# Loads of constant rows, operand pads and transposed maxima placed elsewhere in a differential-attention block

## The edit

The constant rows of groups 2 to 4 are issued in the first block, ahead of the spreads, and each late group has a semaphore of its own. One part of the late groups' key spreads is issued in the first block too. ScalarE takes the second half's first parts ahead of two of its spreads. In runs of 4 steps the transposed maxima stand at step 2 (before, 3), VectorE's pads at steps 0 and 1 (before, 1 and 3), and two side works at step 0 (before, 2). VectorE takes two of GpSimd's 24 pads, in run 5.

```diff
--- before.py
+++ after.py
@@ -45,7 +45,7 @@
 B_ROW = M_ROW + 3 * 4
 SPREAD = 16 * len(TERM_Q)
 CHUNKS = ((0, 2), (2, GROUPS))
-FIRST_ROWS_LOADED = 2
+FIRST_ROWS_LOADED, SECOND_ROWS_LOADED = 2, 5
 
 
 H = 16
@@ -110,7 +110,7 @@
     const_step.next(0)
 
 
-def phase_a1(nc, a, x_all, k, rows_q, rows_k, rq, rk_all, rk, v1, t32, const_step, exps_done, small_loaded, loaded_rows, queries_spread, keys_spread):
+def phase_a1(nc, a, x_all, k, rows_q, rows_k, rq, rk_all, rk, v1, t32, const_step, exps_done, small_loaded, loaded_rows, later_rows, queries_spread, keys_spread):
 
 
     S = NB // FT
@@ -166,6 +166,8 @@
                 sp.dma_start(rk[M_ROW:, n], a["rk_rows"]).then_inc(loaded_rows, 16)
             sp.dma_start(rq[M_ROW:], a["rq_rows"]).then_inc(loaded_rows, 16)
             sp.dma_start(x_all[:], a["x_own"]).then_inc(small_loaded, 16)
+            for n in range(FIRST_ROWS_LOADED, SECOND_ROWS_LOADED):
+                sp.dma_start(rk[M_ROW:, n], a["rk_rows"]).then_inc(later_rows[n], 16)
 
             sp.wait_ge(k_first.sem, 1)
             spread_part(sp, rk_all, rows_k, TERM_K, 0, 0, FT * P, 0, keys_spread[0])
@@ -173,6 +175,7 @@
             spread_part(sp, rk_all, rows_k, TERM_K, 1, 0, FT * P, 0, keys_spread[0])
             sp.wait_ge(k_third.sem, 1)
             spread_part(sp, rk_all, rows_k, TERM_K, 2, 0, FT * P, 0, keys_spread[0])
+            spread_part(sp, rk_all, rows_k, TERM_K, 0, 1, FT * P, 0, keys_spread[1])
 
         @block.vector
         def _(dve):
@@ -285,12 +288,12 @@
             second_of_queries(0)
             act.wait_ge(q_first.sem, 1)
             spread_part(act, rq, rows_q, TERM_Q, 0, 0, OH, 0, queries_spread[0])
+            first_of_keys(1)
+            first_of_queries(1)
             act.wait_ge(q_second.sem, 1)
             spread_part(act, rq, rows_q, TERM_Q, 1, 0, OH, 0, queries_spread[0])
             act.wait_ge(q_third.sem, 1)
             spread_part(act, rq, rows_q, TERM_Q, 2, 0, OH, 0, queries_spread[0])
-            first_of_keys(1)
-            first_of_queries(1)
             second_of_keys(1)
             second_of_queries(1)
             act.wait_ge(q_second.sem, 2)
@@ -667,7 +670,7 @@
         pool.wait_ge(self.m_ready.sem, self.m_ready.at(it, half + 1))
 
 
-def phase_first(nc, a, ps, t32, rows_q, rows_k, rq, rk_all, rk, v1, o_all, k, small, second, const_step, exps_done, small_loaded, loaded_rows, queries_spread, keys_spread):
+def phase_first(nc, a, ps, t32, rows_q, rows_k, rq, rk_all, rk, v1, o_all, k, small, second, const_step, exps_done, small_loaded, loaded_rows, later_rows, queries_spread, keys_spread):
 
 
     with ExitStack() as ctx:
@@ -693,7 +696,6 @@
         ready = sem("ready")
         scaled = sem("scaled", 2)
         large_loaded = sem("large_loaded")
-        later_rows = ctx.enter_context(nc.semaphore("a2_later_rows"))
         bias_step = sem("bias_step", 5)
         bias_moved = ctx.enter_context(nc.semaphore("a2_bias_moved"))
         vector_padded = sem("vector_padded", 2)
@@ -718,7 +720,7 @@
             here = []
             if g == -1:
                 return [("max", 0, u) for u in range(4)] + [("max", 1, 0), ("max", 1, 1), ("rows", 0, 0), ("max", 1, 2), ("max", 1, 3)]
-            if g + 1 < RUNS and at == (4 if blocks_of(g) == NB else 3):
+            if g + 1 < RUNS and at == (4 if blocks_of(g) == NB else 2):
                 here.append(("rows", g + 1, 0))
             if g + 2 < RUNS:
                 each = blocks_of(g + 2) // blocks_of(g)
@@ -738,11 +740,14 @@
                 pe.wait_ge(vector_padded.sem, 3 if g == 0 else 2 * g + 3)
                 pe.wait_ge(scalar_padded.sem, 2 * g + 1)
             else:
-                pe.wait_ge(pool_padded.sem, 3 * (g - GROUPS + 1))
+                n = group_of(g)
+                pe.wait_ge(pool_padded.sem, 2 * (n + 1) if n < 2 else 3 * n + 1)
+                if n < 2:
+                    pe.wait_ge(vector_padded.sem, 18 + n)
                 pe.wait_ge(scalar_padded.sem, 2 * GROUPS - 1 + g - GROUPS + 1)
 
-        POOL_PADS = [(p, hh) for p in range(GROUPS, RUNS) for hh in range(3)]
-        PADS_DONE = [0, 0, 0, 1, 2, 3, 4, 6, 9, 12, 15, 18, 21, 24, 24, 24]
+        POOL_PADS = [(p, hh) for p in range(GROUPS, RUNS) for hh in range(2 if p < GROUPS + 2 else 3)]
+        PADS_DONE = [0, 0, 0, 1, 2, 3, 4, 6, 9, 12, 15, 18, 21, 22, 22, 22]
 
         def wait_rows_turned(engine, g):
             if g < GROUPS:
@@ -795,12 +800,12 @@
 
         @block.sync
         def _(sp):
-            for part in range(3):
+            for part in (1, 2):
                 spread_part(sp, rk_all, rows_k, TERM_K, part, 1, FT * P, 0, keys_spread[1])
             for part in range(3):
                 spread_part(sp, rq, rows_q, TERM_Q, part, 1, P, 0, queries_spread[1])
-            for n in range(FIRST_ROWS_LOADED, GROUPS):
-                sp.dma_start(rk[M_ROW:, n], a["rk_rows"]).then_inc(later_rows, 16)
+            for n in range(SECOND_ROWS_LOADED, GROUPS):
+                sp.dma_start(rk[M_ROW:, n], a["rk_rows"]).then_inc(later_rows[n], 16)
             for chunk in range(len(CHUNKS)):
                 for part in range(3):
                     spread_part(sp, rk_all, rows_k, TERM_K, part, chunk, FT * P, 1, keys_spread[2 + chunk])
@@ -822,8 +827,8 @@
                 if u == 0:
                     if g == 0:
                         pe.wait_ge(loaded_rows, 16 * (FIRST_ROWS_LOADED + 1))
-                    if g == FIRST_ROWS_LOADED:
-                        pe.wait_ge(later_rows, 16 * (GROUPS - FIRST_ROWS_LOADED))
+                    if FIRST_ROWS_LOADED <= g < GROUPS:
+                        pe.wait_ge(later_rows[g], 16)
                     pe.wait_ge(queries_spread[spread_of(g)], SPREAD)
                     wait_padded(pe, g)
                 if i >= ITEM_SLOTS:
@@ -893,13 +898,13 @@
 
             def side(g, at):
                 now = lambda s: g >= GROUPS and (g - GROUPS) * NB + at == s
-                if (g, at) == (2, 2):
+                if (g, at) == (2, 0):
                     pe.wait_ge(const_step.sem, 11)
                     pe.wait_ge(rows_added.sem, 3)
                     nc.tensor.matmul(bank[:, 0:E], k["wpT"][0:PROJ, :], k["simnT"][0:PROJ, :], start=True, stop=True)
                     nc.tensor.matmul(bank[:, E:2 * E], k["bp_column"][0:PROJ, :].broadcast_to([PROJ, P]), k["simnT"][0:PROJ, :],
                                      start=True, stop=True).then_inc(folded.sem, 1)
-                if (g, at) == (5, 2):
+                if (g, at) == (5, 0):
                     pe.wait_ge(folded_taken.sem, 2)
                     pe.wait_ge(o_copied.sem, 4)
                     pe.wait_ge(rows_added.sem, 6)
@@ -1132,8 +1137,10 @@
                 for at in range(blocks_of(g)):
                     for one in items_at(g, at):
                         item(*one)
-                    if g + 3 < GROUPS and at in (1, 3):
-                        pad(g + 3, at // 2)
+                    if g + 3 < GROUPS and at in (0, 1):
+                        pad(g + 3, at)
+                    if g == 5 and at in (0, 1):
+                        pad(GROUPS + at, 2)
                     side(g, at)
             dve.wait_ge(second.m_step.sem, second.m_step.at(0, 2))
 
@@ -1570,11 +1577,12 @@
         keys_spread = [ctx_a.enter_context(nc.semaphore(f"keys_spread{c}")) for c in range(2 * len(CHUNKS))]
         const_step = Count(ctx_a.enter_context(nc.semaphore("const_step")), 11)
         exps_done = Count(ctx_a.enter_context(nc.semaphore("exps_done")), 4)
+        later_rows = [ctx_a.enter_context(nc.semaphore(f"later_rows{n}")) for n in range(GROUPS)]
         loaded_rows = ctx_a.enter_context(nc.semaphore("loaded_rows"))
         small_loaded = ctx_a.enter_context(nc.semaphore("small_loaded"))
-        phase_a1(nc, a, x_all, k, rows_q, rows_k, rq, rk_all, rk, v1, t32, const_step, exps_done, small_loaded, loaded_rows, queries_spread, keys_spread)
+        phase_a1(nc, a, x_all, k, rows_q, rows_k, rq, rk_all, rk, v1, t32, const_step, exps_done, small_loaded, loaded_rows, later_rows, queries_spread, keys_spread)
         ps = ctx.enter_context(nc.psum_tensor("ps", [P, 8, 512], F32))
-        phase_first(nc, a, ps, t32, rows_q, rows_k, rq, rk_all, rk, v1, o_all, k, small, second, const_step, exps_done, small_loaded, loaded_rows, queries_spread, keys_spread)
+        phase_first(nc, a, ps, t32, rows_q, rows_k, rq, rk_all, rk, v1, o_all, k, small, second, const_step, exps_done, small_loaded, loaded_rows, later_rows, queries_spread, keys_spread)
         ctx_a.close()
         phase_second(nc, ps, x_all, k, small, second, out)
```

## The program it belongs to

```python
def _L0_attn_a_ref(x, w_attn, w_proj, ...):        # H, hd = 16, 4
    q, k, v = jnp.split(x @ w_attn, 3, axis=-1)
    q = q.reshape(B, T, 2 * H, hd).transpose(0, 2, 1, 3)
    k = k.reshape(B, T, 2 * H, hd).transpose(0, 2, 1, 3)
    v = v.reshape(B, T, H, 2 * hd).transpose(0, 2, 1, 3)
    q = q * hd ** (-0.5)
    att = jnp.einsum('bhtd,bhsd->bhts', q, k) * (1.0 / math.sqrt(hd))
    att = softmax(where(causal, att, -inf))
    att = att.reshape(B, H, 2, T, T)
    att = att[:, :, 0] - lambda_full * att[:, :, 1]
    out = jnp.einsum('bhts,bhsd->bhtd', att, v)
    out = out * rsqrt(mean(out * out, -1) + EPS) * gamma * (1.0 - LAMBDA_INIT)
    return out.transpose(0, 2, 1, 3).reshape(B, T, C) @ w_proj
x = x + attn_a(layernorm(x)); x = x + ffn(layernorm(x)); x = x + attn_b(layernorm(x)); x = x + ffn(layernorm(x))
```

## The kernel as it stood

| | |
|---|---|
| median of 3 runs | 337.8 us (336.77 to 339.15) |
| profiled execution, its own time | 339.18 us |
| profiled execution, span of the slowest core (core 1) | 337.0 us |
| spans of the other cores | 330.1 to 333.8 us |
| busy on core 1: PE, DVE, ACT, POOL | 268.7, 271.2, 162.2, 217.7 us |
| granted TensorE clock of core 1, mean | 0.908 |

### Its profile

The page is one execution under the profiler, slowest core; times in us unless marked ns, Lnnn a source line. Parts: engine busy times, 40 slices in busy tenths (PEclk is TensorE's granted clock), DMA queues, the critical chain, the costliest instruction groups (busy, mean ns, idle before and its releaser), DMA issues.

```text
span 337.0 us, 6766 instructions; the slowest of 8 cores (330.1 to 337.0 us)
## 1 busy us (share of the span) xinstructions
PE 268.7 (80%) x2720; PEld 203.2 (60%) x2720; DVE 271.2 (80%) x393; ACT 162.2 (48%) x288; POOL 217.7 (65%) x168
## 2 busy tenths in 40 slices
PE   0844088787969999984788899999698987989983
PEld 0611044443645665543687777877687887888871
DVE  2765086889758986579699999999999999999922
ACT  2343054653457775625665564345345544445512
POOL 2002014558594861039999999976899999999700
PEclk9985576999869999995879999999999999999995
DMA  7526948000000000000000000000000000000000
GB/s 161 137 59 114 181 78 286 4 2 2 4 3 3 3 2 2 2 2 0 0 3 1 2 0 2 0 2 0 1 2 0 2 1 2 0 2 0 10 0 8
DMA packets 6222, 9.12 MB, mean 27 GB/s; under 512 B 3056, under 2 KB 5008, under 8 KB 5808
## 3 DMA queue, kind: packets, MB, share of 16 engines
q1 hardware_dynamic: 5616, 7.96, 10.6%
q10 hardware_dynamic: 576, 0.74, 0.9%
HBM read 6.57 MB, written 0.13 MB: 20 GB/s over the span
## 4 chain that ended last, share of the span: by engine, by line
DVE 26%; PE 17%; issue 10%; ACT 2%; DVEq 0%; POOL 0%; POOLq 0%
PE ps L1413 13%; DVE b_ev_ring L1272 13%; DVE b_p_ring L1223 11%; PE ps L616 2%; ACT b_p_ring L1366 1%; PE ps L1430 1%; PE ps L617 1%; PE ps L576 0%; DVE s_bn L476 0%; PE ps L511 0%; DVE s_g L555 0%; DVE b_low L662 0%; DVE b_m L661 0%; DVE s_oh L429 0%; DVE x_all L581 0%
## 5 line engine op out<-in xcount | busy, mean ns | idle before, releaser
L1314 POOL TENSOR_TENSOR b_p_ring<-b_p_ring,b_m 128x2048 f32<-128x2048 f32 (+7 forms) x48 | 156.4, 3300 | 7.4 <-DVE b_p_ring L1223 7.3
L1366 ACT ACTIVATE b_p_ring<-b_p_ring 128x2048 f32<-128x2048 f32 (+7 forms) x48 | 66.3, 1409 | 45.1 <-POOL b_p_ring L1314 45.1
L1029 DVE TENSOR_REDUCE a_blocks_max<-ps 128x4 f32<-128x512 f32 x96 | 62.9, 684 | 25.8 <-PE ps L833 21.5
L1413 PE MATMUL ps<-k_first,b_ev_ring 128*128 128x128 f32 (+3 forms) x576 | 73.1, 278 | 10.4 <-DVE b_ev_ring L1272 10.1
L1223 DVE TENSOR_TENSOR b_p_ring<-ps,b_key 128x2048 f32<-128x2048 f32 (+7 forms) x48 | 79.3, 1657 | 0.9 <-PEq L673 0.6
L1272 DVE TENSOR_TENSOR b_ev_ring<-b_p_ring,ps 128x2048 f32<-128x2048 f32 (+7 forms) x48 | 78.8, 1653 | 0.7 <-ACT b_p_ring L1366 0.7
L1413 PE MATMUL ps<-k_first,b_p_ring 128*128 128x128 f32 (+3 forms) x576 | 73.4, 279 | 5.0 <-ACT b_p_ring L1366 5.0
L1413 PEld LDWEIGHTS ps<-k_first,b_ev_ring 128*128 128x128 f32 (+3 forms) x576 | 63.6, 138 | 15.6 <-DVE b_ev_ring L1272 14.1
L1413 PEld LDWEIGHTS ps<-k_first,b_p_ring 128*128 128x128 f32 (+3 forms) x576 | 64.0, 138 | 8.7 <-ACT b_p_ring L1366 5.7
L1016 ACT ACTIVATE a_ex<-ps 128x512 f32<-128x512 f32 (+1 forms) x96 | 45.1, 489 | 49.4 <-PE ps L879 36.5
L833 PE MATMUL ps<-rk,rq 128*128 128x512 bf16 x80 | 34.4, 442 | 24.7 <-DMA rk<-in_rk_rows 11.0
(11 more groups left out here) (153 smaller groups left out, 210.8 us busy)
## 6 DMA issues: line engine op xcount, KB each, us to landing
rk<-in_rk_rows SPq DMA_DIRECT2D x8, 256.0 KB, 7.7
k_wqkv<-in_wqkv SPq DMA_DIRECT2D x1, 2048.0 KB, 10.9
rk_all<-rows_k SPq DMA_DIRECT2D x12, 96.0 KB, 4.8
a_x_keys<-in_x_keys SPq DMA_DIRECT2D x2, 256.0 KB, 6.5
k_wo<-in_wo SPq DMA_DIRECT2D x1, 512.0 KB, 10.9
k_small<-in_small ACTq DMA_DIRECT2D x1, 419.5 KB, 7.8
rk_all<-rows_k SPq DMA_DIRECT2D x12, 32.0 KB, 4.8
k_halves<-in_halves SPq DMA_DIRECT2D x1, 352.0 KB, 10.2
```

The costliest lines, as they stand in the source:

```text
L1029: nc.vector.tensor_reduce(blocks_max[:, g % 2, u], item_bank(i).rearrange("p (h c) -> p h c", h=4), X, ALU.max).then_inc(item_taken.sem, 1)
L1314: nc.gpsimd.tensor_tensor(pc, pc, over_rows(m[:, half].rearrange("p i h -> p (i h)"), c), ALU.subtract).then_inc(shifted.sem, 1)
L1366: nc.scalar.activation(pc, pc, ACT.Exp).then_inc(exp_done.sem, 1)
L1413: last = nc.tensor.matmul(ps[0:width, bank, b // IB * P:(b // IB + 1) * P], rows[:, r, b:hi].rearrange("p i h -> p (i h)"), k["ident"][:], ...
```

## Forecast, written ahead of the run

TensorE was taken as the engine all else waits for in the first attention's 16 runs. Gains of 10 + 1.2 + 1.4 + 3.7 = 16.3 us, less 1 us for new VectorE waits, gave 322.5 us, range 317 to 328 us.

## Timing with the edit

The kernel now needs 6.4% less time.

The changed kernel took 316.41 us (median of 4 runs, 316.25 to 316.69) against 337.99 us for the kernel before, run beside it: a ratio of 0.9363 (95% interval 0.9329 to 0.9397), 21.6 us less. The profiled execution, of 316.46 us, has spans of 312.0 to 314.4 us on the eight cores; before they were 330.1 to 337.0 us.

What follows compares the result with a forecast made beforehand.

Steps and rivals of the forecast that it cites:

- the constant rows of the late groups: First attention, at 41.45 us: TensorE's 11.04 us wait for all six late copies goes, giving back about 10 us.
- group 2 would start at 30.5 to 31 us: First attention: group 2, then held by its queries landing near 29 us, lets TensorE go on; about 10 us back.
- GpSimd's two pads and the shorter count: TensorE gaps of 1.08 and 2.63 us, ended by GpSimd's pads, should go: 3.7 us.
- the rest was small: Beyond group 2's wait, first attention: small gains from transposed maxima, heads and GpSimd's pads, less new VectorE waits.
- 1.2 us for the transposed maxima: One run's 1.23 us wait for the transposed maxima should mostly vanish with the step moved forward.
- 1.4 us for the heads: TensorE's wait of 1.43 us for the heads goes with their earlier step.
- new waits: VectorE, nearly full where the change acts, brings new waits: 1 us taken off the sum.
- the early copies delay the first groups' spreads: First block: three early copies delay these by half the 2.89 us issue plus their landing.
- the strongest way to the other side: Early copies delay the first groups' spreads and VectorE's earlier pads push maxima back: about 342 us; slower by over 1%: 0.03.

## Afterwards

### Why the prediction was wrong

The time of 316.4 us lies just below the range of 317 to 328 us; the gain was forecast at 15.3 us and is 21.6 us. The main cause of the gain was seen: the constant rows of the late groups. With their loads alone the kernel before took 327.3 instead of 338.2 us, 10.5 us less, and with the loads alone undone the changed kernel took 325.0 us and TensorE waited 10.15 us again on the core that was read. The other two parts are GpSimd's pads, 4.4 us, and the steps moved inside the short runs, 6.6 us. Each of the three is the difference between two kernels in a row, so they make up the whole 21.5 us and don't test each other; taken off last, the loads are worth 8.5 us.

- That group 2 would start at 30.5 to 31 us, held by its queries as the last to land, for about 10 us: the size was right, the hold was not. It starts at 29.9 us in the mean of the cores, 9.6 us earlier than before, but on none of the eight cores does TensorE wait there: its own work for the first groups, whose first maxima start at 22.67 us, comes right up to it. On core 1 the queries' spreads were all issued by 25.12 us, 3.9 us earlier than before instead of 1.9. That the two times lie within 1 us of each other is luck.
- That GpSimd's two pads and the shorter count would give 3.7 us: right in mechanism. Both gaps are gone from the trace, and the part measured 4.4 us.
- That the rest was small, 1.2 us for the transposed maxima and 1.4 us for the heads, less 1 us for new waits, together 1.6 us: this step failed. These steps are worth 6.6 us: with them put back, loads and GpSimd's pads kept, the kernel took 322.8 us. That is 5.0 of the 6.2 us by which the sum fell short. Of the two terms that it had, the transposed maxima gave nothing that can be told from zero when they alone were put back, and the wait for the heads shrank from 1.43 to 0.9 us. Two things were not in the sum.
  - VectorE's last pad. The diff moves it, yet it had no term. The trace of before (core 1) has three gaps of 0.86 us at the first maxima of a run, marked "issue"; its five such gaps sum to 6.3 us, and the forecast took only the two that GpSimd's pads end, 3.7 us. VectorE's pad of the run's last step ends at 51.66 us, and the matmul behind the gap starts at 51.76 us. With these pads alone put back the changed kernel took 4.2 us more.
  - The clock. After the two short gaps at the start of run 2 (1.23 and 0.86 us on core 1), TensorE's granted clock was 0.50 to 0.71 on six of the eight cores from 51.2 to 57.9 us; on the two others, where the first gap was 1.07 and 0.92 us long, it stayed at 1.00. On one core 69 matmuls then took 6.30 us, where 70 in the same stretch of the program took 3.93 us at the full clock. Five useless matmuls in these gaps kept it at 1.00 on all cores and made the kernel before 2.2 us faster. The forecast treated each wait as costing its own length.
- That the early copies delay the first groups' spreads, the strongest way to the other side: it happens, and is small. The first maxima start 1.8 us later than with the loads undone (22.67 against 20.84 us in the mean), and 0.7 us later than before the change, out of some 10 us won behind them. ScalarE's new order in the first block, which had no term, covers the difference: it is the only change left ahead of the first maxima with the loads undone, and they then start 1.15 us earlier than before.
- One us was taken off for new waits on VectorE. The new waits came on GpSimd instead, 3.6 us on core 6 for the transposed maxima, and are already within the 6.6 us.

The rows of VectorE's last pad and of the gap behind it, kernel before, core 1:

```profile
51.32 0.34 DVE L1041 TENSOR_SCALAR rk<-rk_all,k_small 96x512 bf16<-96x512 bf16 x1
...
51.76 0.38 PE L833 MATMUL ps<-rk,rq 128*128 128x512 bf16 x1 [0.86 <-issue]
```

The low clock in run 2 could have been what the wait of 11 us left behind. It was not: without that wait, and with the steps as before, the clock there stood at 0.50 to 0.61 on all eight cores; with that wait kept and the short gaps filled it stood at 1.00. The Trainium skill, in "TensorE: Matmul & The Clock Gate", section "A second HAM failure mode: psum-queue depth-cycling", tells of a kernel in which small idle stretches between groups of matmuls make the clock swing between its two levels. The traces here agree: 0.50 to 0.61 with gaps of 0.8 to 1.23 us, 1.00 with the first two of them filled.

Which part of the new loads ended the long wait was not tried: that group 2 waits for its own copy alone, or that this copy is issued early. On core 1 before, the six copies were issued from 29.1 us on and took at least 4.9 us to land, so none was there ahead of 34.0 us. By this estimate the wait for one copy alone, without an earlier issue, gives back at most some 7.5 of the 11.04 us on that core.

The late start of the first groups goes with the early copies. In the changed kernel VectorE waited on all eight cores, 0.84 to 2.46 us, for the first key spreads, which are issued behind the copies in the same queue. The longest wait is that of core 6; before, the pads that read these spreads started on that core at 21.68 us without such a wait, and with the loads undone none of the cores has it. First the changed kernel, then the one before:

```profile
23.01 0.88 DVE L1046 TENSOR_SCALAR rk<-rk_all,k_small 96x512 bf16<-96x512 bf16 x3 [2.46 <-DMA rk_all<-rows_k]
```

```profile
21.68 0.87 DVE L1041 TENSOR_SCALAR rk<-rk_all,k_small 96x512 bf16<-96x512 bf16 x3 [0.62 <-PEq L118]
```

The Trainium skill, in "DMA: Bandwidth & Descriptors", section "Queues, rings and completion order", says that each DMA engine takes a ring's descriptors in order. The 2.46 us fit it, but don't tell the order in the ring from the mere traffic of the copies.

In the profiled executions the slowest core gained 22.6 us and the mean of the cores 19.9 us: the spans lie closer together after the change (312.0 to 314.4 us against 330.1 to 337.0 us). With the loads alone they already do (324.0 to 325.0 us). In these executions the long wait ended between 37.5 and 41.5 us on the eight cores; with the loads alone group 2 starts between 29.4 and 30.1 us. So part of what the loads gave the slowest core is that the cores went on together: in the mean of the cores the last output comes 8.6 us earlier with the loads alone. Why the long wait ended so differently was not tested.

### What to carry to other kernels

When a wait for a transfer is long, see first whether the wait counts more than it needs (here all six copies where one was wanted), and what else stands ahead of the transfer in its queue. Then sum up every short gap of the engine that sets the pace, also those marked "issue", by looking at which instruction of another engine ends just ahead of each; ask of each gap whether the clock falls behind it, as that can cost nearly as much again (here 1.6 to 2.1 us behind two gaps of 2.1 us together). Whether a low clock costs time by itself can be tested cheaply by filling the gap with work that nobody reads.

### What the runs showed of the hardware

Adding matmuls made a kernel faster: five of 128 by 512 put into two gaps of about 1 us took 2.2 us off 338 us, as the granted clock behind them stayed at 2.4 GHz. The wait of 8.7 to 10.5 us just ahead was still there in that kernel. On core 4 of the kernel before the clock stood at 0.51 from the end of this wait, at 39.3 us, to 44.5 us with TensorE busy, and at 1.00 from there to the first short gap. The two cores whose clock stayed at 1.00 from 51.2 to 57.9 us took about 5.4 us for the interval in which the other six took 7.0 to 7.5 us, with the same instructions; the first of the two short gaps was 1.07 and 0.92 us long on these two, and 1.23 to 1.24 us on the six.
